# Graph attention and expert FFN on one core: where VectorE loads its block numbers, and how many wait carriers an addition has

## The chip, the cores and the metric

One core of one Trainium2 chip. The time is device microseconds of one execution, the median of the runs shown. Engines: PE = TensorE, DVE = VectorE, ACT = ScalarE, POOL = GpSimd, SP = SyncE, each with a queue of its own.

## The reference, cut to what matters

6250 nodes of 256 features, 100000 edges sorted by destination. First a graph attention layer with 8 heads of 32 channels, then a feed-forward layer of 8 experts; both with a residual. The change lies in the first:

```python
h = (x @ W).reshape(N, H, C)
alpha = leaky_relu(a_src[src] + a_dst[dst], 0.2)
amax = segment_max(alpha, dst)
ex = exp(alpha - amax[dst])
denom = segment_sum(ex, dst)
out = segment_sum(h[src] * (ex / (denom[dst] + 1e-16)), dst)
```

## The kernel before, in words

A first part projects the nodes and writes a table with one row of 264 floats a node (8 heads of 32 channels and one attention term). Then comes the graph loop. The edges are cut into 196 windows of 512 edges; a step handles one window for one block of 128 destination nodes, a window that spans a block border has two steps, and three steps make a batch (UN = 3). There are 82 batches (NBATCH).

For each window GpSimd issues four indirect DMAs that gather 128 table rows each into a ring of 12 windows (L663); 784 in all. SP waits for each window to land and tells the others (landed), waits until the window that will be overwritten has been weighed, and then tells GpSimd (freed, L640 to L647). ScalarE waits on landed before it copies the attention terms of a batch (take_asrc, L687).

The engines work on several batches at once. A helper `slots` runs over the steps s of the pipeline, and at each step calls a list of stages in the order written, each for batch s - lag; the first 16 steps and the last ones are written out, the others are a hardware loop whose body holds 16 steps (EIR = 16). So the order on VectorE is a list written by hand (L1060 to L1067). Its stages in one step, by the lines that matter here:
- edge marks and one-hots of batch s (L862 to L887), alpha of batch s-2 (with_dst L896 to bounded L911), the bias shift in every second step of the loop (L846);
- weigh([0]) of batch s-2 (L1030): gathered rows times exp(alpha), 128x1024; it waits for ScalarE's exponentials (a_ex);
- accumulate([2]) of batch s-3 (L1053): adds a PSUM sum to the 264 floats of a block in acc, at an address from a register;
- weigh([1]) and weigh([2]) of batch s-2;
- presence (L963 to L967), rescale of batch s-2 (L1040, address from a register), candidates (L971), scan (L916, needs ScalarE's mT, L702), and the running maximum (L976 to L1010) and its splitting (L946 to L954), between them last_max (L921);
- last_max_part(0) (L929), then blocks of batch s-1, then accumulate([0]) of batch s-2 (L1053), last_max_part(1) (L931), accumulate([1]), last_max_part(2) and (3).

blocks (L1014, load in L600) reads six numbers of a batch from the table btab into registers: its three block numbers, used by rescale and accumulate, and its three offsets in the ring, used by weigh. There are two sets of registers, for even and odd batches. The first that reads a batch's set is weigh([0]) in the next step.

TensorE's stages in a step (L819): node_max (L799), turn_oh (L783), turn (L772), total(0) and (1), turn_max (L790, needs scan), total(2) and (3), spread (L763, needs the split maximum L954), total(4) and (5). The totals (L814) of step u of a batch add up the weighed rows in a PSUM bank; total(4) needs the bank that accumulate([0]) has emptied (d_acc).

Of the kernel before, what the change touches and what calls it, by code (L numbers as in the profile page):

```python
# [29 lines left out]
UN = 3  # L30
# [14 lines left out]
def wait_for(eng, sem, count):  # L45

    if isinstance(count, int) and count <= 0:
        return
    eng.wait_ge(sem, count)

def own(eng, carrier):

    eng.sem_inc(carrier, 1)  # L54
# [36 lines left out]
def build(nc, x, ed, srcw, dstp, W, att_s, att_d, bias, ln_s, ln_b, gate_w, gate_b, w1, b1, w2, b2, out):  # L91
# [40 lines left out]
    with ExitStack() as ctx:  # L132
# [3 lines left out]
        def sem(name):  # L136
            return ctx.enter_context(nc.semaphore(name))
# [29 lines left out]
        gate, gate_sp, gate_pe, gate_act, gate_dve = (sem(n) for n in ("gate", "gate_sp", "gate_pe", "gate_act", "gate_dve"))  # L167
# [358 lines left out]
        with ExitStack() as c2:  # L526
# [3 lines left out]
            def sem2(name):  # L530
                return ctx.enter_context(nc.semaphore(name))
# [46 lines left out]
            d_tab, d_pre, d_drel, d_mk, d_oh, d_scan, d_lm, d_mk5, d_c, d_mp, d_al, d_msg, d_sc, d_acc = (  # L578
                sem2("d_" + n) for n in "tab pre drel mk oh scan lm mk5 c mp al msg sc acc".split())
# [23 lines left out]
            def split_regs(eng, regs):  # L603
                return ([eng.snap(q, min_val=0, max_val=NB - 1) for q in regs[0:UN]],
                        [eng.snap(q, min_val=0, max_val=OFFT) for q in regs[UN:2 * UN]])
# [218 lines left out]
            def _(dve):  # L824
# [55 lines left out]
                def one_hot(j):  # L880
                    def f(t, r, n):
                        if j == 0:
                            dve.wait_ge(d_drel, t + 1)
                            wait_for(dve, p_nm, t - 1)
                            wait_for(dve, a_f32, t - 1)
                            wait_for(dve, p_oh, 2 * (t - 1))
                        o = dve.tensor_scalar(ohb[:, r % 2, j, :], iota_n[:, :], drel[:, r % 2, j:j + 1], None, ALU.is_equal)  # L887
                        if j == NJ - NA - 1:
                            o.then_inc(d_oh, 1)
                    return f  # L890
# [34 lines left out]
                def last_max_part(i):  # L925
                    def f(t, r, n):
                        dve.wait_ge(d_lm, N_LM * t + 1 + i)
                        if i == 0:
                            o = dve.tensor_copy(lmb[:, 0, :, 0:HEADS], lm[:, :, :])  # L929
                        elif i == 1:  # L930
                            o = dve.tensor_tensor(lmr[:, :, :], lm[:, :, :], lmb[:, 0, :, 0:HEADS], ALU.subtract)  # L931
                        elif i == 2:
                            o = dve.tensor_copy(lmb[:, 1, :, 0:HEADS], lmr[:, :, :])
                        else:
                            o = dve.tensor_tensor(lmb[:, 2, :, 0:HEADS], lmr[:, :, :], lmb[:, 1, :, 0:HEADS], ALU.subtract)
                        o.then_inc(d_lm, 1)
                    return f

                def node_max_part(i):
                    def f(t, r, n):  # L940
                        m = mfv[:, :, 1:H1].rearrange("p h u -> p u h")
                        hi, mid, lo = (dmb[:, r % 2, k, :, HEADS:2 * HEADS] for k in range(3))
                        if i == 0:
                            dve.wait_ge(d_c, N_C * t + 8)
                            wait_for(dve, p_de, t - 1)
                            o = dve.tensor_copy(hi, m)  # L946
                        else:
                            dve.wait_ge(d_mp, N_MP * t + i)
                        if i == 1:
                            o = dve.tensor_tensor(mxr[:, :, :], m, hi, ALU.subtract)  # L950
                        elif i == 2:
                            o = dve.tensor_copy(mid, mxr[:, :, :])
                        elif i == 3:
                            o = dve.tensor_tensor(lo, mxr[:, :, :], mid, ALU.subtract)  # L954
                        o.then_inc(d_mp, 1)
                    return f
# [60 lines left out]
                def weigh(us):  # L1017
                    def f(t, r, n):
                        _, off = split_regs(dve, regs_b[r % 2])
                        for u in us:  # L1020
                            if u == 0:
                                dve.wait_ge(a_ex, t + 1)
                                if isinstance(t, int) and t == 0:
                                    dve.wait_ge(s_bias, 32)
                                own(dve, gate_dve)
                            wait_for(dve, p_agg, NQ * (t - 1) + (u + 1) * NQ // UN)
                            own(dve, gate_dve)
                            g = Gf2[:, bass.ds(off[u], SUB * ROW)].rearrange("p (a g) -> p a g", g=GC)[:, :, 0:HC]
                            e = ex[:, u * SUB:(u + 1) * SUB].rearrange("p s h -> p (s h)")
                            dve.tensor_tensor(W4[:, u * SUB:(u + 1) * SUB].rearrange("p s h g -> p (s h) g")[:, :, 0:HC], g,  # L1030
                                              e.unsqueeze(2).to_broadcast([P, SUB * HEADS, HC]), ALU.mult).then_inc(d_msg, 1)
                    return f
# [9 lines left out]
                def accumulate(us):  # L1042
                    def f(t, r, n):
                        b, _ = split_regs(dve, regs_b[r % 2])
                        for u in us:
                            if u == 0:
                                dve.wait_ge(d_sc, t + 1)
                            wait_for(dve, d_acc, UN * t + u)
                            own(dve, gate_dve)
                            dve.wait_ge(p_agg, NQ * t + (u + 1) * NQ // UN)  # L1050
                            own(dve, gate_dve)
                            a = acc[:, bass.ds(b[u] * ROW, ROW)]
                            dve.tensor_tensor(a, a, bAG[(r + u) % 2][:, 0:ROW], ALU.add).then_inc(d_acc, 1)  # L1053
                    return f

                def zeroed(t, r, n):
# [3 lines left out]
                slots(dve, NBATCH, EIR, [  # L1060
                    (0, edge_marks), (0, scan_marks), (2, with_dst), (2, alpha), (2, less_max), (2, bounded),
                    (0, one_hot(0)), (0, one_hot(1)), (0, shift_bias),
                    (2, weigh([0])), (3, accumulate([2])), (2, weigh([1])), (2, weigh([2])), (1, presence), (2, zeroed), (2, rescale),
                    (1, candidates), (0, scan), (1, of_superstep), (1, with_adst), (0, last_marks), (1, leaky), (1, running), (1, final),
                    (1, before), (1, node_max_part(0)), (1, change), (1, node_max_part(1)), (1, node_max_part(2)), (0, last_max),
                    (1, node_max_part(3)), (0, last_max_part(0)), (1, blocks), (2, accumulate([0])), (0, last_max_part(1)),
                    (2, accumulate([1])), (0, last_max_part(2)), (0, last_max_part(3))])  # L1067

        ti = tabs[:, 0:NT]
# [649 lines left out]
```

## Time and profile before

| | |
|---|---|
| median of 3 runs | 1833.92 us (1832.22 to 1835.08) |
| profiled execution | 1832.18 us |
| its span, first to last instruction | 1830.5 us |
| granted TensorE clock, mean | 0.929 |
| busy: PE, DVE, ACT, POOL | 77%, 70%, 52%, 50% |

The profile is of one execution. A row of a timeline has the start and the duration in us, the engine, the line, the operation and its tiles, and in brackets the idle time before it with what ended it; rows of the same operation in a row are merged ("x2"). Rows of an engine's sequencer (DVEq, ACTq, SPq) are register moves, loads and carriers; they are not counted as busy.

### The profile page before, as it was taken

To read this page: it belongs to the slowest core of one execution; us is meant where nothing else is said; L and a number is where in the kernel's file an instruction comes from. 1 tells how busy PE (TensorE), PEld (TensorE's weight loads), DVE (VectorE), ACT (ScalarE), POOL (GpSimd) and SP (SyncE) were. 2 spreads that over 40 slices of the span, in tenths; PEclk is the share of its full clock that TensorE was granted. 3 is DMA by queue.
4 is the path that set the end of the run, shared out by engine and by line. 5 is a ranking of instruction groups with operands and counts; after the bars stand their busy time and mean duration, and the time that the engine had idled before them with its cause. 6 is when DMAs were issued, how large, how long until landed. Compare 5 with 4: busy or idle time off the path is not lost. (4 is left out here: it accounts for less than half of the span.)

```text
span 1830.5 us, 43417 instructions
## 1 busy us (share of the span) xinstructions
PE 1411.0 (77%) x11515; PEld 1045.2 (57%) x11515; DVE 1277.4 (70%) x4196; ACT 951.4 (52%) x2663; POOL 924.2 (50%) x992
## 2 busy tenths in 40 slices
PE   5735777777777777777777777768729999999997
PEld 4524655655655555555555555527626676666765
DVE  6545888888878887888878888699643544544534
ACT  4565777676666766677666767336622112112121
POOL 0175777777777777677767772070022323223211
PEclk9958999999999999999999999886559999999999
DMA  6353444444443343334334342243587333224300
GB/s 217 106 149 89 110 110 108 108 109 109 107 111 103 104 107 101 102 104 109 102 97 108 102 104 48 82 148 70 119 179 233 108 87 111 74 65 110 86 3 7
DMA packets 136386, 192.53 MB, mean 105 GB/s; under 512 B 53461, under 2 KB 103488, under 8 KB 136124
## 3 DMA queue, kind: packets, MB, share of 16 engines
q0 software_dynamic: 46400, 128.83, 26.3%
q1 hardware_dynamic: 89276, 62.03, 12.7%
q14 instruction: 112, 0.92, 0.2%
q10 hardware_dynamic: 576, 0.39, 0.1%
q8 instruction: 22, 0.36, 0.1%
HBM read 164.75 MB, written 35.61 MB: 109 GB/s over the span
## 5 line engine op out<-in xcount | busy, mean ns | idle before, releaser
L663 POOL DMA_INDIRECT G<-table,srcs x784 | 749.0, 955 | 284.3 <-issue 207.5
L814 PE MATMUL bank<-x_sb,oh 128*128 128x264 f32 x1968 | 516.5, 408 | 111.5 <-DVE acc L1053 65.5
L814 PEld LDWEIGHTS bank<-x_sb,oh 128*128 128x128 f32 x1968 | 365.9, 196 | 197.6 <-issue 136.4
L1030 DVE TENSOR_TENSOR x_sb<-G,bank 128x1024 f32<-128x1024 f32 x246 | 291.9, 1214 | 12.3 <-issue 5.0
L1633 ACT ACTIVATE G<-bank,b1s 128x465 f32<-128x465 f32 (+1 forms) x128 | 85.5, 668 | 383.3 <-PE bank L1606 383.3
L725 ACT ACTIVATE dist<-iota_n,drel 128x128 bf16<-128x128 f32 x820 | 248.8, 397 | 0.0
L1574 POOL DMA_INDIRECT out<-ohT,tabs x64 | 67.4, 1053 | 284.2 <-DVE ohT L1686 272.0
L1053 DVE TENSOR_TENSOR acc<-acc,bank 128x264 f32 x246 | 104.9, 426 | 124.7 <-issue 110.4
L1566 POOL DMA_INDIRECT acc<-rows_d,tabs x64 | 64.8, 1012 | 184.5 <-POOLq L1075 132.1
L693 ACT ACTIVATE bank<-a 128x96 f32<-128x96 f32 x82 | 20.8, 254 | 248.2 <-DVE a L911 239.0
L1651 DVE COPY oh<-bank 128x512 f32<-128x512 f32 x32 | 20.7, 686 | 164.7 <-PE bank L1596 164.6
L709 ACT COPY ohT<-bank 128x768 bf16<-128x768 bf16 x164 | 122.8, 802 | 0.7 <-PE bank L783 0.7
L740 ACT CAST oh<-ohT 128x1536 f32<-128x1536 bf16 x82 | 119.4, 1456 | 0.0
L790 PE MATMUL bank<-ident,fm 96*128 96x96 f32 x82 | 23.0, 280 | 121.5 <-DVE fm L916 121.4
L1617 PE MATMUL bank<-acc,G 128*128 128x256 f32 (+1 forms) x512 | 112.6, 381 | 1.4 <-ACT G L1633 0.8
L1617 PE MATMUL bank<-w2f,G 128*128 128x256 f32 (+1 forms) x512 | 112.6, 381 | 0.6
L1606 PE MATMUL bank<-oh,w1f 128*128 128x512 f32 (+1 forms) x256 | 109.1, 585 | 0.8 <-DVE oh L1651 0.8
L1606 PE MATMUL bank<-oh,acc 128*128 128x512 f32 (+1 forms) x256 | 106.2, 573 | 0.0
L734 ACT ACTIVATE ohT<-dist 128x1280 bf16<-128x1280 bf16 x82 | 104.1, 1270 | 2.6
L1617 PEld LDWEIGHTS bank<-acc,G 128*128 128x128 f32 (+1 forms) x512 | 94.1, 185 | 18.9 <-issue 1.9
L1617 PEld LDWEIGHTS bank<-w2f,G 128*128 128x128 f32 (+1 forms) x512 | 94.1, 185 | 17.5 <-issue 2.0
L763 PEld LDWEIGHTS bank<-dmb,ohT 128*128 128x128 bf16 x2952 | 80.0, 96 | 35.5 <-DVE dmb L954 22.1
(263 smaller groups left out, 2414.0 us busy)
## 6 DMA issues: line engine op xcount, KB each, us to landing
G<-table,srcs POOLq DMA_INDIRECT x784
acc<-in_L_ffn_w SPq DMA_DIRECT2D x8, 1024.0 KB, 7.6
table<-hrow SPq DMA_DIRECT2D x49, 132.0 KB, 1.7
rows_d<-G SPq DMA_DIRECT2D x7, 899.5 KB, 12.6
out<-rows_d SPq DMA_DIRECT2D x1, 6250.0 KB
rows_d<-acc SPq DMA_DIRECT2D x6, 1024.0 KB, 8.4
G<-in_x SPq DMA_DIRECT2D x3, 1664.0 KB, 17.4
w1f<-in_L_ffn_w SPq DMA_DIRECT2D x4, 1024.0 KB, 5.3
```

What stands on the lines that cost most here:

```text
L663: pool.indirect_dma_start(Gf2[:, o:o + ROW], None, table, bass.IndirectOffsetOnAxis(srcs[:, w * SUB + j:w * SUB + j + 1], 0)).then_inc(s_g ...
L709: act.copy(ohTb[:, r % 2, half * NH:(half + 1) * NH, :].rearrange("p j e -> p (j e)"), bOHb[half]).then_inc(a_oh, 1)
L725: o = act.activation(dist[:, i, :], iota_n[:, :], ACT.Abs, scale=-1.0, bias=drel[:, r % 2, NJ - NA + i:NJ - NA + i + 1])
L734: act.activation(ohb[:, r % 2, NJ - NA:NJ, :], dist[:, :, :], ACT.Relu, scale=-1.0, bias=1.0).then_inc(a_one, 1)
L740: act.copy(oh[:, r % 2], ohb[:, r % 2]).then_inc(a_f32, 1)
L763: mm = pe.matmul(bDE[:, j * 16:j * 16 + 16], ohTb[:, r % 2, j, :], dmb[:, r % 2, i, j // SUB, :], start=(i == 0), stop=(i == 2))
L814: mm = pe.matmul(bAG[(r + u) % 2][:, 0:ROW], oh[:, r % 2, j, :], W[:, j * ROW:(j + 1) * ROW], start=(s == 0), stop=(s == SUB - 1))
L1030: dve.tensor_tensor(W4[:, u * SUB:(u + 1) * SUB].rearrange("p s h g -> p (s h) g")[:, :, 0:HC], g, e.unsqueeze(2).to_broadcast([P, SUB * H ...
L1053: dve.tensor_tensor(a, a, bAG[(r + u) % 2][:, 0:ROW], ALU.add).then_inc(d_acc, 1)
L1606: mm = pe.matmul(bank[2 + c % 4][:, 0:used[r % 2]], w1s[r // 2][:, k, c * P:(c + 1) * P], xT[r % 2][:, k, 0:used[r % 2]], start=(k == 0), ...
L1617: mm = pe.matmul(bank[6 + m % 2][0:pm, 0:D], h1[r % 2][:, c, m * P:m * P + pm], w2s[r // 2][:, c, :], start=(c == 0), stop=(c == FC - 1))
L1633: act.activation(h1[r % 2][:, c, 0:used[r % 2]], bank[2 + c % 4][:, 0:used[r % 2]], ACT.Relu, bias=b1s[:, bass.ds(e * FC + c, 1)]).then_in ...
```

## The change

The stage blocks moves from before accumulate([0]) to behind weigh([2]), ahead of presence, in the same step and for the same batch. In accumulate, the first addition (u = 0) waits no longer for the addition before it (d_acc), which rescale of the same batch has waited for already; the other two keep that wait, and each addition has one carrier for all its waits. In weigh, the wait for a_ex gets a carrier of its own only in batch 0.

```diff
                                 dve.wait_ge(a_ex, t + 1)
                                 if isinstance(t, int) and t == 0:
                                     dve.wait_ge(s_bias, 32)
-                                own(dve, gate_dve)
+                                    own(dve, gate_dve)
                             wait_for(dve, p_agg, NQ * (t - 1) + (u + 1) * NQ // UN)
                             own(dve, gate_dve)
...
                             if u == 0:
                                 dve.wait_ge(d_sc, t + 1)
-                            wait_for(dve, d_acc, UN * t + u)
-                            own(dve, gate_dve)
+                            else:
+                                dve.wait_ge(d_acc, UN * t + u)
                             dve.wait_ge(p_agg, NQ * t + (u + 1) * NQ // UN)
                             own(dve, gate_dve)
...
-                    (2, weigh([0])), (3, accumulate([2])), (2, weigh([1])), (2, weigh([2])), (1, presence), (2, zeroed), (2, rescale),
+                    (2, weigh([0])), (3, accumulate([2])), (2, weigh([1])), (2, weigh([2])), (1, blocks), (1, presence), (2, zeroed), (2, rescale),
...
-                    (1, node_max_part(3)), (0, last_max_part(0)), (1, blocks), (2, accumulate([0])), (0, last_max_part(1)),
+                    (1, node_max_part(3)), (0, last_max_part(0)), (2, accumulate([0])), (0, last_max_part(1)),
```

## Rows read from the trace of the kernel before

**Rows 1.** The page, its first line.

```profile
span 1830.5 us, 43417 instructions
```

**Rows 2.** Stretches: start:end, length, busy us and instructions per engine, clock, DMA.

```profile
core 0: us, PE busy (x) PEld busy (x) DVE busy (x) ACT busy (x) POOL busy (x), PEclk, DMA share, GB/s
...
86.00:159.00 73.00, 18.66 (x252) 15.26 (x253) 32.72 (x123) 37.05 (x86) 46.66 (x48) 0.57 0.48 120
159.00:553.30 394.30, 298.39 (x3477) 233.30 (x3477) 328.91 (x1203) 281.59 (x854) 299.20 (x312) 0.98 0.42 109
553.30:1116.50 563.20, 417.24 (x4910) 324.71 (x4907) 462.06 (x1697) 390.11 (x1195) 403.14 (x424) 0.98 0.40 104
```

**Rows 3.** Waits of DVE, 159 to 1116: total us, times, longest us.

```profile
DVE acc L1053 <- issue: 104.8, 142, 1.4
```

**Rows 4.** Timeline of DVE in one batch.

```profile
802.44 2.34 DVE L1030 TENSOR_TENSOR x_sb<-G,bank 128x1024 f32<-128x1024 f32 x2
804.70 0.15 DVE L963 TENSOR_SCALAR t<-bank 128x12 f32<-128x12 f32 x1
...
808.08 0.22 DVE L929 CAST lmb<-lm 128x96 bf16<-128x96 f32 x1
809.56 0.43 DVE L1053 TENSOR_TENSOR acc<-acc,bank 128x264 f32 x1 [1.27 <-issue]
...
810.42 0.43 DVE L1053 TENSOR_TENSOR acc<-acc,bank 128x264 f32 x1 [0.27 <-issue]
```

**Rows 5.** Sequencers, same batch, by line: ns min/median/max, first to last start.

```profile
L1040 DVEq FUSED_REGOPS  x1: 64/64/64, 802.6 to 802.6; - x1
L600 DVEq TENSOR_LOAD <-tabs x1: 806/806/806, 808.2 to 808.2; - x1
L600 ACTq TENSOR_LOAD <-tabs x1: 758/758/758, 808.3 to 808.3; - x1
L604 DVEq MOVE  x1: 36/36/36, 809.0 to 809.0; - x1
L54 DVEq EVENT_SEMAPHORE  x2: 21/21/21, 810.0 to 810.2; - x2
```

**Rows 6.** Timeline of DVE: scan of batches 4 and 81, last addition.

```profile
171.95 0.41 DVE L916 TENSOR_TENSOR_SCAN fm<-mT,bank 96x128 f32<-96x128 f32 x1
...
1148.28 0.41 DVE L916 TENSOR_TENSOR_SCAN fm<-mT,bank 96x128 f32<-96x128 f32 x1
...
1175.28 0.43 DVE L1053 TENSOR_TENSOR acc<-acc,bank 128x264 f32 x1 [1.35 <-PE bank L814]
```

**Rows 7.** Timeline of POOL: gathers that open and end the unheld stretch.

```profile
159.05 0.94 POOL L663 DMA_INDIRECT G<-table,srcs  x1 [11.16 <-SPq L54]
...
553.33 0.95 POOL L663 DMA_INDIRECT G<-table,srcs  x1 [0.30 <-issue]
```

**Rows 8.** Timeline of ACT, same batch as rows 4.

```profile
807.39 1.45 ACT L740 CAST oh<-ohT 128x1536 f32<-128x1536 bf16 x1
808.75 0.19 ACT L717 COPY adu<-adst 128x8 f32 x1
```

**Rows 9.** Timeline of PE, same batch and start of the next.

```profile
808.19 1.06 PE L763 MATMUL bank<-dmb,ohT 128*128 128x16 bf16 x36
810.13 2.02 PE L814 MATMUL bank<-x_sb,oh 128*128 128x264 f32 x8 [0.89 <-DVE acc L1053]
...
814.60 2.04 PE L814 MATMUL bank<-x_sb,oh 128*128 128x264 f32 x8 [0.54 <-DVE x_sb L1030]
```

**Rows 10.** Timelines of ACT and DVE behind the hold before 159 us.

```profile
157.69 0.54 ACT L687 COPY scm<-G 128x32 f32 x3 [17.95 <-SPq L54]
...
159.30 0.42 DVE L916 TENSOR_TENSOR_SCAN fm<-mT,bank 96x128 f32<-96x128 f32 x1 [14.94 <-ACT mT L702]
```

**Rows 11.** By line: gathers and SP's carriers, ns min/median/max, first to last start.

```profile
L663 POOL DMA_INDIRECT G<-table,srcs x784: 944/948/1290, 86.9 to 1115.2; - x196
...
L54 SPq EVENT_SEMAPHORE  x528: 17/17/17, 87.3 to 1119.7; - x176
```

## Prediction

> **What bounds the kernel now.** The profiled execution has a span of 1830.5 us [rows 1] and took 1832.18 us; the median of the three runs is 1833.92, so I work against 1832.18 and add 1.74 at the end. I first cut the span into stretches by what GpSimd does [rows 2]: the graph loop runs from about 86 to 1176 us, and all 784 gathers (L663) lie in its first three stretches. VectorE is busy 83% and 82% of the two long ones, GpSimd 76% and 72%, TensorE 76% and 74% at a granted clock of 0.98. No engine is full, so busy shares do not decide; I went on to who waited for whom on VectorE [rows 3]. Between 159 and 1116 us its one large idle item is the addition L1053, 104.8 us over 142 gaps, released by "issue", that is, by nothing on another engine. So VectorE sets the pace of a batch, and its own instruction stream makes it idle.
>
> The timeline of one batch shows the place [rows 4]: the cast L929 ends at 808.30, the first addition starts at 809.56 after 1.27 us idle, the second at 810.42 after 0.27. The sequencer's rows say what fills these gaps [rows 5]: a register load from 808.2 that takes 0.806 us, the next register move at 809.0, then carriers (L54). Before the second addition two carriers stand at 810.0 and 810.2.
>
> The same scan L916 ran at 171.95 (batch 4) and 1148.28 (batch 81) [rows 6]: 77 batches in 976.3 us, 12.68 us each.
>
> There is a second bound close behind. From 159.05 to 553.33 GpSimd issued 312 gathers without a long hold [rows 2, 7], 1.264 us each. A batch needs 784/82 = 9.56 of them, 12.08 us. That is only 0.60 us under VectorE's 12.68.
>
> **The load moved.** At the old place it costs VectorE the stretch from 808.2 to 809.0 with its address operation, 0.85 us [rows 5]. At the new place it stands behind the last two weighings (2.34 us from 802.44) and ahead of presence (804.70) [rows 4]. There the sequencer is ahead of its engine: it made the address of rescale, four engine instructions past the weighings, at 802.6 [rows 5], 2.1 us before presence starts. So 0.85 us fits with about 1.2 us to spare: cost 0, covered by the weighings. If that cover were gone it would cost the same 0.85. Does a load run beside engine work? ScalarE answers: its load from 808.3 for 0.758 us [rows 5] lies over the cast L740 (to 808.84), and the copy L717 starts at 808.75, inside the load [rows 8]. VectorE's own load began while L929 ran. The load is no DMA, it passes no entry of SP's or GpSimd's queue, and what it writes is first used in the next batch's weighing.
>
> **The carriers.** Each addition gets one carrier where it had two; the ones of rows 5 are 0.2 us apart. I take 0.2 for the second addition and 0.15 for the first; both ends are 0 and 0.27, the whole gap before the second. The third addition and the first weighing also lose one each, ahead of long engine work: 0, or at most 0.1 in batches without the bias shift. No wait is added: the second addition still waits for the first, the first no longer for the batch before, which was done long ago.
>
> Behind it in the queue is nothing that would now be late. TensorE's spread L763 ends at 809.25 and the totals held by the first addition start at 810.13 after 0.89 idle [rows 9]; they can come at 809.25. From there TensorE needs 814.60 - 0.54 - 810.13 = 3.93 us to its next totals, so 813.2, while the weighing that these wait for ends about 1.2 us earlier than now, at 813.3. TensorE just keeps up.
>
> VectorE's saving is 0.85 + 0.35 = 1.2 us a batch. Alone it would bring batch 81's scan forward by 77 x 1.2 = 92 us, to 1056.
>
> [...]
>
> **What is late next: the gathers.** Batches at 11.5 us would use 9.56 gathers faster than GpSimd's 12.08 us. The hold before 159.05 stays, since ScalarE waited there for SP and not for VectorE [rows 10]. GpSimd then has 736 of its 784 gathers to issue; the last starts at 159.05 + 735 x 1.264 = 1088.1 instead of 1115.2 [rows 7, 11]. SP's last wait on them ended at 1119.7 [rows 11], 4.5 us behind that start, so the last gather has landed at 1092.6. When ScalarE is released by a landing, VectorE's scan follows 1.6 us later (157.69 to 159.30) [rows 10]: 1094.2. Two windows come in 10.1 us, less than VectorE's 11.5, so it can lag by 1.4 us a batch, two batches in a row 2.8; I take 2 and keep 0 to 4. So batch 81's scan is at 1096.2 instead of 1148.28 [rows 6], 52.1 us earlier. After it come two more batches' worth of the saving before the last addition at 1175.28: 2.4 us. What follows 1176 does not change.
>
> Sum: 52.1 + 2.4 = 54.5 us. 1832.18 - 54.5 = 1777.7, and with 1.74 the median is 1779. Of the 92 us that VectorE gives up, some 40 are lost to the gathers.
>
> **Rivals.** (1) The load is not hidden: it waits for the weighings to end. Then presence is 0.85 us late and only the carriers count: 77 x 0.35 = 27, so 1832.18 + 1.74 - 27 = 1807. The load of ScalarE over its own cast speaks against it [rows 5, 8], though for another engine. With the carriers at their lower end of 0 besides, nothing is left: 1834. Chance 0.10, of which 0.04 for this no change. [...]
> (2) TensorE eats part of it, as the 0.1 us between 813.2 and 813.3 is thin. If the saving were 0.5 us a batch, under the 0.60 at which gathers bind, the gain is 77 x 0.5 = 38: 1795. Chance 0.06.
> (3) Gathers do not bind: 92 + 2 us, 1740. It needs GpSimd under 1.21 us a gather, and its shortest issue is 0.944 with 0.30 between [rows 7, 11], 1.24. Chance 0.02.
> (4) Slower: with VectorE denser, GpSimd's issues (L663) take longer. As they set the end now, this decides at 54.5/736 = 0.074 us more each, 1.34 us a gather in all. The longest seen is 1.29 + 0.30 = 1.59 [rows 7, 11]; if every one rose to 1.40, some two fifths of the way there, the time would be 1779 + 736 x 0.136 = 1879. Against it: an issue was busy 0.97 us with VectorE 45% busy and 0.96 and 0.95 with 83% and 82% [rows 2]. [...] Chance 0.04.
>
> **How the numbers follow.** The forecast has 0.78. Its own range: every issue at 1.25, near the shortest, takes 10 us more off and no lag 2, which makes 1767; a lag of 4 and 12 us of slower issues make 1793. Together with rival 2 and rival 1 at 1807 and a few us for what these terms leave open, the range of 1766 to 1812 leaves out under 0.2. A measurement of this kernel can tell about 0.2% from no change. Faster by more: 0.78 + 0.06 + 0.06 + 0.02 = 0.92; within: 0.04; slower: 0.04.
>
> **What would show it.** In the changed profile: the idle before the first addition falls from 1.27 to about 0.2 us, before the second from 0.27 to about 0.1; the load stands at the weighings and presence follows them without idle; gathers run at 1.26 us from 159 us to their end at about 1088, with SP's holds nearly gone; a new idle on VectorE before the scan L916, released by ScalarE's mT (L702), as once in the old trace; the last addition near 1121. I am wrong if presence waits behind the load, if the gathers are still held by SP after 553 us, or if an issue takes over 1.3 us.

## The result, and the profile after

The changed kernel takes 1790.0 us (median; 1787.65 to 1790.92) against 1833.07 for the kernel before (1830.33 to 1835.08): a ratio of 0.9764, 95% interval 0.9747 to 0.9781. It is 43 us faster; 54.5 were forecast. The profiled execution took 1790.01 us, 42.2 less than that of before. The page's first line and the stretches of the loop, in the columns of [rows 2]:

```profile
span 1788.3 us, 43090 instructions
```

```profile
86.00:159.00 73.00, 18.36 (x249) 14.76 (x249) 32.99 (x123) 36.98 (x86) 46.63 (x48) 0.57 0.47 120
159.00:553.30 394.30, 316.84 (x3672) 255.22 (x3673) 343.92 (x1260) 297.94 (x896) 298.64 (x312) 0.93 0.42 109
553.30:1100.00 546.70, 431.58 (x4894) 343.22 (x4893) 467.59 (x1716) 400.05 (x1202) 405.84 (x425) 0.92 0.41 107
```

In the same 394.3 us VectorE now issues 1,260 instructions where it issued 1,203 [rows 2], while GpSimd issues the same 312 gathers in the same busy time. Batches now go only as fast as the gathers come. VectorE's timeline of one batch, to lay beside [rows 4]:

```profile
799.55 0.22 DVE L929 CAST lmb<-lm 128x96 bf16<-128x96 f32 x1
799.97 0.43 DVE L1053 TENSOR_TENSOR acc<-acc,bank 128x264 f32 x1 [0.20 <-issue]
...
800.73 0.43 DVE L1053 TENSOR_TENSOR acc<-acc,bank 128x264 f32 x1 [0.17 <-issue]
...
805.09 2.34 DVE L1030 TENSOR_TENSOR x_sb<-G,bank 128x1024 f32<-128x1024 f32 x2
807.35 0.16 DVE L963 TENSOR_SCALAR t<-bank 128x12 f32<-128x12 f32 x1
...
809.27 0.42 DVE L916 TENSOR_TENSOR_SCAN fm<-mT,bank 96x128 f32<-96x128 f32 x1 [1.10 <-ACT mT L702]
```

The idle before the first addition is 0.20 us where it was 1.27, before the second 0.17 where it was 0.27. The sequencers' row of the same batch says where the load went:

```profile
L600 DVEq TENSOR_LOAD <-tabs x1: 808/808/808, 804.8 to 804.8; - x1
```

It runs from 804.8 to 805.6, while the weighings L1030 hold the engine to 807.4, and presence (L963) follows them without idle. The scan L916 carries the new wait: nothing of VectorE is late, ScalarE's mT is, because its batch's rows have not landed. ScalarE, which copies from those rows first, waited for SP's carrier that tells of the landing:

```profile
807.62 0.54 ACT L687 COPY scm<-G 128x32 f32 x3 [4.00 <-SPq L54]
```

VectorE's waits from 159 to 1090 us (total, times, longest):

```profile
DVE acc L1053 <- PE bank L814: 28.5, 52, 1.8
DVE fm L916 <- ACT mT L702: 22.1, 11, 15.1
DVE lm L921 <- PE bank L790: 17.5, 23, 1.2
DVE acc L1053 <- issue: 14.7, 72, 0.6
...
DVE nl L862 <- DMA ei<-in_ed: 9.4, 4, 3.4
```

"Issue" before the additions fell from 104.8 us [rows 3] to 14.7. What came for it are waits on other engines, and in the last line one of a kind that was not in the forecast: four waits on the DMA of the batch's edges. Of the 22.1 us at the scan, 15.1 are the one hold at the start, which the kernel before had too [rows 10]; the new ones are ten and make 7.0 us. Most of the new waiting stands behind TensorE (L814 and L790, 46.0 us), and TensorE in turn waited for ScalarE, and ScalarE for the landings, in the same stretch:

```profile
PE bank L772 <- ACT scm L687: 96.3, 37, 4.4
ACT scm L687 <- SPq L54: 82.9, 39, 4.4
```

In the kernel before, the first of these was 14.9 us in 25 waits from 159 to 1090 us, and no wait of the second kind is listed there. In the batch above, TensorE's eight totals behind such a wait of 4.05 us took 3.18 us, where eight took 2.02 in rows 9. Where GpSimd's gathers start again and, by line, the gathers and SP's carriers (the columns of [rows 7, 11]):

```profile
159.89 0.94 POOL L663 DMA_INDIRECT G<-table,srcs  x1 [11.14 <-SPq L54]
```

```profile
L663 POOL DMA_INDIRECT G<-table,srcs x784: 945/954/1347, 87.8 to 1087.4; - x196
```

```profile
L54 SPq EVENT_SEMAPHORE  x528: 17/17/18, 88.2 to 1091.9; - x176
```

The last gather starts at 1087.4 (forecast 1088.1), and SP is through with its waits at 1091.9. The end of the loop on VectorE is the one place that is off:

```profile
1045.00 0.18 DVE L862 TENSOR_TENSOR nl<-ei 128x24 f32<-128x24 int32 x1 [0.88 <-DMA ei<-in_ed]
...
1059.38 0.18 DVE L862 TENSOR_TENSOR nl<-ei 128x24 f32<-128x24 int32 x1 [2.06 <-DMA ei<-in_ed]
...
1075.23 0.18 DVE L862 TENSOR_TENSOR nl<-ei 128x24 f32<-128x24 int32 x1 [3.38 <-DMA ei<-in_ed]
...
1089.77 0.18 DVE L862 TENSOR_TENSOR nl<-ei 128x24 f32<-128x24 int32 x1 [3.08 <-DMA ei<-in_ed]
...
1108.39 0.40 DVE L916 TENSOR_TENSOR_SCAN fm<-mT,bank 96x128 f32<-96x128 f32 x1
...
1132.00 0.43 DVE L1053 TENSOR_TENSOR acc<-acc,bank 128x264 f32 x1 [1.40 <-PE bank L814]
```

Batch 81's scan (L916) is at 1108.39, not at 1096.2, and four of the last batches waited for their edges first. SP's code says why they are late. Its loop goes over groups of three windows; in group g it issues the edge loads of batches up to g + LEAD, with LEAD = 15, and then waits for the group's three windows. A batch uses 196/82 = 2.39 windows, so a group of three is 1.26 batches' worth: the batches catch up with their edge loads, from a lead of some 15 to none at the end.

### The profile page after: what moved, and what is told of

Its sections match the earlier page's. It is cut to its first block and busy times, and to the rows that moved or that the text cites. A ratio compares the mean times of both kernels' runs of the same rounds, so it can differ in the third digit from the quotient of the medians.

```text
span 1788.3 us, 43090 instructions
## 1 busy us (share of the span) xinstructions
PE 1425.3 (80%) x11515; PEld 1071.4 (60%) x11515; DVE 1277.3 (71%) x4196; ACT 960.9 (54%) x2663; POOL 926.6 (52%) x992
## 5 line engine op out<-in xcount | busy, mean ns | idle before, releaser
L814 PE MATMUL bank<-x_sb,oh 128*128 128x264 f32 x1968 | 555.4, 432 | 14.9 <-DVE x_sb L1030 13.6
L814 PEld LDWEIGHTS bank<-x_sb,oh 128*128 128x128 f32 x1968 | 393.4, 210 | 104.6 <-issue 32.6
L1030 DVE TENSOR_TENSOR x_sb<-G,bank 128x1024 f32<-128x1024 f32 x246 | 291.8, 1213 | 7.9 <-ACT bank L693 3.9
L772 PE MATMUL bank<-ident,scm 128*96 128x128 f32 x82 | 25.8, 314 | 151.5 <-ACT scm L687 125.1
L1053 DVE TENSOR_TENSOR acc<-acc,bank 128x264 f32 x246 | 104.8, 426 | 52.0 <-PE bank L814 33.6
L687 ACT COPY scm<-G 128x32 f32 x246 | 44.3, 243 | 116.2 <-SPq L54 115.0
L772 PEld LDWEIGHTS bank<-ident,scm 128*96 128x96 f32 x82 | 10.9, 133 | 159.3 <-issue 158.8
```

The costliest lines, as they stand in the source:

```text
L814: mm = pe.matmul(bAG[(r + u) % 2][:, 0:ROW], oh[:, r % 2, j, :], W[:, j * ROW:(j + 1) * ROW], start=(s == 0), stop=(s == SUB - 1))
```

## The experiments

Theory: VectorE's own stream paced a batch; both parts shorten it, the load being hidden behind the weighings; then the gathers set the pace, and at the very end late edges add 7 to 12 us. Rivals: the load is not hidden; the carriers cost nothing; TensorE or slower gathers hold the rest. Medians are given with the ratio to the kernel before, measured on the same chip in the same job (1832.86, 1833.66, 1832.85 and 1834.06 us).

**One part alone, load.** The kernel before with only the slot moved:

```diff
-  (2, weigh([2])), (1, presence), (2, zeroed), (2, rescale),
+  (2, weigh([2])), (1, blocks), (1, presence), (2, zeroed), (2, rescale),
...
-  (0, last_max_part(0)), (1, blocks), (2, accumulate([0])),
+  (0, last_max_part(0)), (2, accumulate([0])),
```

> The kernel before with the load moved and the carriers left as they were. Theory (the end of the loop is set by the gathers and by SP's edge loads, not by VectorE): a saving of 0.85 us a batch brings VectorE's own time for batch 81's scan to 1148 - 65 = 1083 us, still ahead of what the gathers and edge loads allow, so the time is that of the changed kernel, 1790 to 1793 us. Rival (the 43 us gained are VectorE's own saving, which was smaller than worked out): the load's share, 0.85 of 1.2, of 43 us: 30 us, 1803 us.

Measured: 1789.84 us (1788.40 to 1793.10), ratio 0.9768 [0.9748, 0.9789]. As much as the whole change. Its last gather starts at 1090.3 us. The gathers stop the gain at that point, so the carriers are worth nothing on top of it in this kernel.

**One part alone, carriers.** The changed kernel with the slot put back, so that of its diff only this is left, and in weigh the carrier for a_ex only in batch 0:

```diff
-  wait_for(dve, d_acc, UN * t + u)
-  own(dve, gate_dve)
+  else:
+      dve.wait_ge(d_acc, UN * t + u)
```

> The changed kernel with the load put back ahead of the first addition. Theory: the carriers save 0.32 to 0.35 us a batch (the gaps after the change are 0.20 and 0.17 us, and 0.85 of the old 1.27 was the load), no other bound is reached, so 77 batches give 25 to 27 us: 1806 to 1809 us. Rival (a carrier costs nothing): 1833 us.

Measured: 1805.89 us (1804.71 to 1807.26), ratio 0.9849 [0.9831, 0.9868]: 27 us for the carriers alone, so they do cost time. The edit also drops the first addition's wait for the addition before it and weigh's carrier; they are not told apart here.

**Edges earlier.** The changed kernel with SP's later edge loads paced by the batches that they serve:

```diff
-  last = min(NBATCH, 4 * g + 2 if UN * (g + 1) + AHEAD <= RING else g + LEAD + 1)
+  last = min(NBATCH, 4 * g + 2 if UN * (g + 1) + AHEAD <= RING else max(g + LEAD + 1, UN * g * NBATCH // NWIN + 10))
```

> The changed kernel with SP's edge loads paced by batches instead of windows in the second half. Theory (the last batches wait for edges that SP loads only 15 groups of windows ahead): VectorE's 9.4 us of waits for the edges at L862 go, the scan of batch 81 comes at about 1097 instead of 1108, and the time is 1779 us (1776 to 1783). Rival (the last landing and the chain behind it on ScalarE and TensorE set the end): no change, 1788 to 1792 us.

Measured: 1781.92 us (1777.95 to 1782.71), ratio 0.9717 [0.9699, 0.9734]. ScalarE's and VectorE's timelines of the end (batches 79, 80 and 81), and SP's carriers:

```profile
1075.33 0.54 ACT L687 COPY scm<-G 128x32 f32 x3 [4.30 <-SPq L54]
1085.81 0.55 ACT L687 COPY scm<-G 128x32 f32 x3
1096.54 0.53 ACT L687 COPY scm<-G 128x32 f32 x3
```

```profile
1076.98 0.42 DVE L916 TENSOR_TENSOR_SCAN fm<-mT,bank 96x128 f32<-96x128 f32 x1 [1.17 <-ACT mT L702]
...
1090.39 0.41 DVE L916 TENSOR_TENSOR_SCAN fm<-mT,bank 96x128 f32<-96x128 f32 x1
...
1101.19 0.40 DVE L916 TENSOR_TENSOR_SCAN fm<-mT,bank 96x128 f32<-96x128 f32 x1
```

```profile
L54 SPq EVENT_SEMAPHORE  x528: 17/17/17, 86.8 to 1090.9; - x176
```

No wait on edges is left there, and batch 81's scan comes 7.2 us earlier with the gathers ending at the same 1087.4. So the edges account for 7.2 of the 12.2 us. The other 5 are lag: the gathers last held batch 79, at 1075.33. From there SP needs 15.6 us to its last wait, while VectorE needs 13.4 and 10.8 us for the next two batches. Batches 80 and 81 are no longer held by the landings. The first of them is longer because VectorE waited 2.3 us in it for TensorE, 1.2 at the addition L1053 and 1.1 at L921. TensorE came late out of its own wait for batch 79:

```profile
1076.01 0.42 PE L772 MATMUL bank<-ident,scm 128*96 128x128 f32 x1 [4.33 <-ACT scm L687]
...
1076.44 3.79 PE L814 MATMUL bank<-x_sb,oh 128*128 128x264 f32 x8
...
1080.18 2.63 PE L814 MATMUL bank<-x_sb,oh 128*128 128x264 f32 x8
```

Eight totals took 2.02 us one batch later.

**The same pacing without the change.** The kernel before with this one edit:

> The kernel before with SP's later edge loads issued earlier, paced by the batches that they serve, as in the run that gave the changed kernel 8 us. Theory (edges late at the end are a wait that only the faster loop meets): no change, 1830 to 1836. Rival (late edges already cost the kernel before some of its end): 1822 to 1828.

Measured: 1831.69 us (1829.58 to 1834.55), ratio 0.9999 [0.9989, 1.0008]. Late edges are a wait that only the faster loop meets.

**Gathers out of the way.** The changed kernel with half as many gathers, each of a double row:

```diff
-  table = nc.dram_tensor("table", [NB * P, ROW], F32).ap()
+  table = nc.dram_tensor("table", [NB * P, 2 * ROW], F32).ap()
...
-  for j in range(SUB):
+  for j in range(0, SUB, 2):
...
-    pool.indirect_dma_start(Gf2[:, o:o + ROW], None, table,
+    pool.indirect_dma_start(Gf2[:, o:o + 2 * ROW], None, table,
```

> The changed kernel with half as many gathers, each of a double row: the table holds every row twice side by side, so the second and fourth row of each four are copies of the first and third and the sums are not the reference's. Theory (gathers bind in the changed kernel): without that bound VectorE's whole saving shows, 77 x 1.2 + 2.4 = 95 us, about 1740 us. Rival 1 (TensorE binds next): between 1740 and 1780. Rival 2 (gathers do not bind): 1788 to 1792 us.

Measured: 1743.92 us (1741.48 to 1745.99), ratio 0.9509 [0.9490, 0.9528]. The total agrees with 1740 partly by chance: the last addition comes 72.5 us earlier than in the changed kernel (1059.51), but 28.5 of these are lost behind the loop, where the span from the last addition to the end grows from 656.3 to 684.8 us. What makes that part longer with the doubled table is not settled. Of kernels with pairs the loop alone is therefore read, from the scan of batch 4 to that of batch 81.

**Each part with pairs.** The same edit on the kernel before, on load alone and on carriers alone:

> The kernel before, with half as many gathers: each fetches a double row of 2,112 bytes from a table that holds every row twice, so the second and fourth row of each four are copies of the first and third. GpSimd then stands far from binding. Read by the loop, from the scan of batch 4 to that of batch 81, as the start and the part behind the loop differ. Theory (VectorE alone paced the kernel before): the 77 batches take 976 us as before, within 5 us, 12.68 us each; the whole some 1833 minus up to 10 us of the shorter hold at the start plus up to 30 us behind the loop: 1820 to 1865. Rival (the gathers already held the kernel before): the 77 batches get shorter by 10 us or more.

> The kernel before with only the load moved, and with half as many gathers of double rows (the second and fourth row of each four are copies). What the load alone gives VectorE. Theory: 0.85 us a batch, 77 x 0.85 = 65 us less in the loop than with the kernel before and the same gathers (some 911 us from scan 4 to scan 81). Rival (the moved load gives more, as with both parts 1.33 us a batch were seen and not 1.2): 75 us or more. Rival (half hidden): under 50 us.

> The kernel before with only the carriers joined, and with half as many gathers of double rows (the second and fourth row of each four are copies). Theory: 0.35 us a batch, 27 us less in the loop than with the kernel before and the same gathers. [...] Rival (with both parts 1.33 us were seen, so the carriers give 0.48): 37 us.

Measured: 1847.72 us (ratio 1.0068 [1.0052, 1.0083]), 1776.28 (0.9681 [0.9666, 0.9696]) and 1823.75 (0.9938 [0.9922, 0.9953]). The 77 batches as stretches, in the columns of [rows 2]: the kernel before as it was, then with pairs before, load alone, carriers alone, and both:

```profile
171.95:1148.28 976.33, 728.29 (x8547) 567.80 (x8547) 807.82 (x2959) 681.60 (x2081) 692.49 (x726) 0.98 0.39 103
```

```profile
164.66:1133.20 968.54, 726.05 (x8547) 569.67 (x8547) 801.78 (x2960) 682.02 (x2082) 341.31 (x360) 0.98 0.38 103
```

```profile
165.82:1064.70 898.88, 715.43 (x8547) 564.12 (x8547) 803.32 (x2959) 682.03 (x2083) 341.92 (x360) 0.98 0.41 111
```

```profile
165.46:1111.40 945.94, 712.64 (x8547) 562.62 (x8547) 800.62 (x2960) 681.99 (x2082) 340.95 (x360) 0.99 0.39 105
```

```profile
162.14:1036.00 873.86, 701.03 (x8547) 556.09 (x8547) 800.54 (x2959) 681.81 (x2082) 341.90 (x360) 0.99 0.43 114
```

The second number is the length. Against 968.54 the load gives 69.7 us (0.90 a batch; 65 expected), the carriers 22.6 (0.29; 27 expected), both 94.7 (1.23): they add up to within 2.4 us. The 1.33 us for both parts in two of the rivals is (976.33 - 873.86)/77, against the kernel before with all its gathers. The control itself lost 7.8 us, between what the theory (at most 5) and the rival (10 or more) said: the gathers were not quite free before, though 6.0 of the 7.8 are VectorE's own busy time (807.82 to 801.78), so hardly waiting.

**More loads at the new place.** First the same load two and four times in a row:

```diff
-  (1, blocks), (1, presence),
+  (1, blocks), (1, blocks), (1, blocks), (1, blocks), (1, presence),
```

> The changed kernel with half as many gathers of double rows (the second and fourth row of each four are copies), in which VectorE sets the pace, and the register load issued twice in a row at its new place. Read by the loop from the scan of batch 4 to that of batch 81, 873.9 us with one load. Theory (the load lies behind the weighings, where the sequencer is 2.1 us ahead): two loads of 0.85 us still fit, at most 0.1 us a batch more: 874 to 882 us in the loop, 1742 to 1752 in all. Rival (the load isn't hidden there, and the saving came from the old place alone): 0.85 us a batch more, 65 us: 939 us in the loop, some 1809.

> As before, with the register load issued four times in a row at its new place. Theory: four loads take 3.4 us of the sequencer, 1.3 us more than the 2.1 us that it is ahead there, so presence is late by 1.0 to 1.5 us in each batch: 77 to 115 us more in the loop than with one load (951 to 989 us), 1820 to 1860 in all. Rival (loads run wholly beside the engine, however many): no more than 10 us. Rival (no load is hidden): 3 x 0.85 x 77 = 196 us more.

Measured: 1744.64 us (1742.22 to 1745.20; ratio 0.9516 [0.9498, 0.9534]) and 1744.28 (1743.55 to 1745.23; 0.9519 [0.9502, 0.9535]). Neither tests more than one load. In the trace with "four", the sequencer's row over 45 us, the time of four batches, holds five loads:

```profile
L600 DVEq TENSOR_LOAD <-tabs x5: 806/807/810, 783.2 to 828.4; - x5
```

One per batch: the equal loads had become one. So four different ones were made:

```diff
-  row_regs(dve, regs_b[r % 2], t)
+  [dve.load(q[r % 2], btab[:, bass.ds(t * RW + s, len(q[0]))])
+   for q, s in zip((regs_b, *regs_x), (0, 1, 2, 0))]
...
-  _, off = split_regs(dve, regs_b[r % 2])
+  off = [dve.snap(q[r % 2][3], min_val=0, max_val=OFFT) for q in (regs_b, regs_x[0], regs_x[1])]
```

> The changed kernel with half as many gathers of double rows (the second and fourth row of each four are copies), and four different register loads in a row at the new place, of 6, 6, 6 and 7 block numbers into four sets of registers that the weighings and the rescale then use (in the two runs with two and four equal loads the trace shows one load a batch, so those said nothing). Read by the loop from the scan of batch 4 to that of batch 81, 873.9 us with one load. In the trace with one load it ends 1.9 us before presence starts. Theory (a load runs beside the weighings, so only what exceeds them costs): three more loads of 0.81 to 0.9 us, 2.5 to 2.75 us, less 1.8 to 1.9 us of cover: 0.6 to 1.0 us a batch, 46 to 77 us: 920 to 951 us in the loop, 1790 to 1821 in all; presence stands idle by that much behind the weighings. Rival (loads run beside the engine however many there are): no more than 10 us, some 1745. Rival (a load costs its own time wherever it stands): 2.5 to 2.75 us a batch, 193 to 212 us: some 1940 to 1955.

Measured: 2030.13 us (2025.64 to 2034.91), ratio 1.107 [1.1043, 1.1096], above every expectation. One batch on VectorE, the load rows of its sequencer, each by itself (ns, and where it starts; the last line holds the third and the fourth load), and VectorE's waits from 200 to 1000 us:

```profile
603.46 2.35 DVE L1030 TENSOR_TENSOR x_sb<-G,bank 128x1024 f32<-128x1024 f32 x2
608.04 0.17 DVE L963 TENSOR_SCALAR t<-bank 128x12 f32<-128x12 f32 x1 [2.23 <-issue]
```

```profile
L1015 DVEq TENSOR_LOAD <-tabs x1: 814/814/814, 603.0 to 603.0; - x1
...
L1015 DVEq TENSOR_LOAD <-tabs x1: 1408/1408/1408, 604.0 to 604.0; - x1
...
L1015 DVEq TENSOR_LOAD <-tabs x2: 1046/1228/1410, 605.5 to 606.9; - x2
```

```profile
DVE t L963 <- issue: 127.8, 54, 3.0
DVE acc L1053 <- PE bank L814: 53.2, 68, 1.6
```

The loads run from 603.0 to 608.0, the first two and the beginning of the third while the engine is at its weighings (to 605.81), and only what reaches past these shows as idle: 2.23 us here, 127.8/54 = 2.4 us in the mean. The mechanism is the theory's, and neither "beside the engine however many" nor "its own time wherever it stands" fits: the three more loads took 4.2 us (603.8 to 608.0) and made 2.4 us of idle. The size was wrong twice. The loads took 1.41, 1.41 and 1.05 us and not 0.81 to 0.9. And the scan, which stands behind presence, comes later, and TensorE waits for it before its next totals. These two rows are of the same batch:

```profile
609.68 0.28 PE L790 MATMUL bank<-ident,fm 96*128 96x96 f32 x1 [4.30 <-DVE fm L916]
609.96 3.60 PE L814 MATMUL bank<-x_sb,oh 128*128 128x264 f32 x8
```

With one load, TensorE's wait there was 1.64 us and the eight totals took 2.02. TensorE's granted clock over the 77 batches is 0.84 here and 0.99 with one load. So VectorE's waits on L814 are 53.2 us in these 54 batches, 1.0 us each, where the run with one load had 8.7 us in the same stretch, some 0.1 each; how much of that is the late scan and how much the lower clock is not separated. The loop took 1148.7 us (scans at 165.28 and 1314.0), 274.8 more than with one load or 3.6 a batch, of which 2.4 and 0.9 are these two waits. The total alone would not have told the theory from the last rival: at the measured sizes that rival gives 77 x 3.87 = 298 us. The idle of 2.4 us against loads of 4.2 does.

**Edges paced from the start.** The changed kernel with

```diff
-  last = min(NBATCH, 4 * g + 2 if UN * (g + 1) + AHEAD <= RING else g + LEAD + 1)
+  last = min(NBATCH, 4 * g + 2 if UN * (g + 1) + AHEAD <= RING else UN * g * NBATCH // NWIN + 10)
```

> The changed kernel with SP's edge loads paced by the batches that they serve, from the start on. So the edges never run late at the end, and fewer edge loads stand ahead of the first waits on gathers. Theory: the 11.2 us for which GpSimd and ScalarE waited for SP at 148 to 159 us get shorter by most of their length, and the gathers, which set the end, all come earlier by that much: 8 to 11 us below the run that paces only the late ones (1781.9), so 1771 to 1774. Rival (another wait takes the place of that hold, for instance on the ring of gathered rows or on edges that now come late at the start): 1779 to 1783.

Measured: 1768.83 us (1767.56 to 1772.46), ratio 0.9644 [0.9631, 0.9657], 13.1 us under the run that paces the late loads only, where 8 to 11 were expected. In that run GpSimd's hold was 13.04 us long, and here it is gone, while the gathers begin 3.7 us later (90.2 against 86.5). The last gather starts 10.2 us earlier (1077.2 against 1087.4), and the profiled executions differ by 8.2 us (1780.69 and 1772.46); the rest of the 13.1 has no row that shows it. Of the kernels that do the whole computation it is the fastest. Its gathers by line, and GpSimd's waits over the loop:

```profile
L663 POOL DMA_INDIRECT G<-table,srcs x784: 945/947/1205, 90.2 to 1077.2; - x196
```

```profile
POOL G L663 <- issue: 200.8, 658, 0.5
POOL G L663 <- SPq L54: 38.1, 125, 0.3
```

No wait on SP is longer than 0.3 us, which is also the gap between two gathers that nothing holds: 784 of them at (1077.2 - 90.2)/783 = 1.26 us are now nearly all of the loop.

## Why the prediction was right, and where it was off

- **VectorE's own stream sets the pace: right.** With half the gathers the kernel before lost only 7.8 of 976.3 us.
- **The load, 0.85 us a batch and hidden behind the weighings: right**, 0.90 measured. With four loads, only what outlasted the weighings became idle.
- **The carriers, 0.35 us: 0.29 measured.** In one batch of the run with carriers alone and pairs the first gap was 1.10 us in place of 1.27 and the second 0.17 in place of 0.27; 0.15 and 0.2 had been taken, so the second was sized at twice what it gave. The carriers were worth 22.6 us of loop with pairs, and 27 us in the kernel without. Measured for both parts is 1.23, forecast was 1.2; that the sums lie so close is partly luck, as the load gave 0.05 more and the carriers 0.06 less. The 43 us do not rest on it, as the load alone reaches them.
- **The gathers bind next, the last one at 1088.1: right**, 1087.4. GpSimd issued one every 1.26 us and was held by SP for 11.14 us at the start, as before. Rival 3's bound of 1.21 us a gather is 11.48/9.56 = 1.20; nothing hangs on it.
- **The step that failed is the lag behind the last landing.** I took 2 us (0 to 4) from the landing's scan to batch 81's, so 1096.2; the scan came at 1108.39, 12.2 us later. Pacing the edges showed 7.2 of them to be late edge loads on SP. I had looked at SP's queue only for what the moved load passes, not for what SP itself would bring too late for faster batches. The other 5 are in the lag itself. I took two windows a batch, so VectorE would fall behind by 1.4 us in each and by 2.8 in two. But for the last two batches SP needed only 15.6 us, the time of about three windows and not four, and VectorE needed 24.2 and not 23, so it fell behind by 8.6 us (13.4 + 10.8 - 15.6). In VectorE's 24.2 are 2.3 us of waits for TensorE, which I had put at nothing ("TensorE just keeps up", reckoned at a granted clock of 0.98).
- **The tail and the rest.** From the scan to the last addition 23.6 us, 3.4 less than before where 2.4 were taken; what follows took 656.3 us, 1.1 more. So 12.2 - 1.0 + 1.1 = 12.3 us are missing of 54.5, and 42.2 is what the profile shows.
- **Rivals.** Load not hidden: refuted by load alone, which gave the 43 us by itself. TensorE eats part: its totals cost VectorE 28.5 us of waits while the gathers pace it; with pairs, where TensorE's waits for ScalarE's copy fell to 9.9 us, VectorE's saving came in full, so TensorE did not limit the gain, but for some 2 us at the end. Gathers don't bind: refuted by the cadence; the run with pairs shows what it would have been. Slower gather issues: busy 298.64 us for 312 against 299.20 [rows 2].

## What to carry to other kernels

Read what the sequencer does between two engine instructions: a register load cost its full time here, 0.90 us a batch, where the engine had only a cast of 0.22 us left to do, and nothing behind weighings of 2.34 us that outlasted it. When the loop is made faster, recompute the lead of every prefetch in the units in which the consumer runs; the one that is paced by another counter here (groups of three windows against batches of 2.39) ran out at the end, where batches waited up to 3.38 us for their edges. And of two parts that relieve the same engine, the second can be worth nothing once the next bound is reached: here 43 and 27 us alone, 43 together.

## What had not been expected of the hardware

The four register loads of the run with four different ones, in the order written, took different times: six numbers from the start of a row of eight 0.81 us, six from the second place 1.41, six from the third 1.41, seven from the start 1.05. Why was not tried. VectorE's 2,959 instructions of the 77 batches were busy 807.8 us beside 726 gathers and 800.5 to 803.3 beside 360 double ones, but 821.0 in the run with four different loads, also with double gathers; so the gathers are not shown to be the cause. TensorE's granted clock in the same batches fell from 0.98 to 0.93 where the gathers pace the loop, and is 0.98 to 0.99 in the runs with pairs and one load. In total TensorE did not wait more where it fell: its waits for other engines from 200 to 1000 us add up to 201 us before, 163 in the changed kernel and 158 with both parts and pairs. What differs is single long waits, as for ScalarE's copy: 85.8 us in 33 waits of up to 4.4 us in the changed kernel, 14.4 in 24 before, 9.9 in 4 with pairs. Its 8,547 matmul records were busy 728.3 us before and 743.4 in the changed kernel.
